# Queries stored once in float32, and split into an upper and a lower part by each visit of the edge stage

## The edit

The query table is 256 columns wide instead of 512 and holds the float32 query. In the first layer ScalarE copies it out of PSUM, and VectorE's subtraction of the rounded part is gone. In the edge stage each visit loads 128 x 256 instead of 128 x 512; ScalarE's copy rounds it into the upper part, and VectorE then subtracts that from the loaded query, in the second group, between its one-hot matrix and its dot products. TensorE and the next load now wait for VectorE's subtraction.

```diff
-    q_tab = nc.dram_tensor("q_tab", (NP, 2 * H), F32, kind="Internal").ap()
+    q_tab = nc.dram_tensor("q_tab", (NP, H), F32, kind="Internal").ap()
...
-        q_out = sb("q_out", [P, OUT, 2 * H], F32R)
+        q_out = sb("q_out", [P, OUT, H], F32)
...
                     if t >= SLOTS:
-                        pe.wait_ge(q_low, t - SLOTS + 1)
+                        pe.wait_ge(q_copied, t - SLOTS + 1)
...
-                def round_q(t):
+                def copy_q(t):
                     act.wait_ge(q_done, t + 1)
                     if t >= OUT:
                         act.wait_ge(q_stored[t % OUT], 16 * (t // OUT))
-                    nc.scalar.copy(q_out[:, t % OUT, 0:H], q_ps[:, t % SLOTS, 0:H]).then_inc(q_high, 1)
+                    nc.scalar.copy(q_out[:, t % OUT, :], q_ps[:, t % SLOTS, 0:H]).then_inc(q_copied, 1)
...
-                def low_q(t):
-                    if 0 <= t < TILES:
-                        dve.wait_ge(q_high, t + 1)
-                        if t >= OUT:
-                            dve.wait_ge(q_stored[t % OUT], 16 * (t // OUT))
-                        nc.vector.tensor_tensor(q_out[:, t % OUT, H:2 * H], q_ps[:, t % SLOTS, 0:H], q_out[:, t % OUT, 0:H], ALU.subtract).then_inc(q_low, 1)
...
-        q_next = sb("q_next", [P, 2 * H], F32)
+        q_next = sb("q_next", [P, H], F32)
...
-                    nc.scalar.copy(q_win[:], q_next[:]).then_inc(q_ready, 1)
+                    nc.scalar.copy(q_win[:, 0:H], q_next[:]).then_inc(q_high_ready, 1)
...
+                def low_queries():
+                    dve.wait_ge(q_high_ready, visit.cur)
+                    nc.vector.tensor_tensor(q_win[:, H:2 * H], q_next[:], q_win[:, 0:H], ALU.subtract).then_inc(q_ready, 1)
...
                                 one_hot(c)
+                                if c == 1:
+                                    low_queries()
                                 dot_rows(c, 0)
```

More of the change, by code:

```diff
@@ L180, in _ @@
                     sp.wait_ge(zero_ready, 1)
-                    sp.dma_start(q_tab[TILES * P:NP, :], zeros[:]).then_inc(zeroed, 16)
+                    sp.dma_start(q_tab[TILES * P:NP, :], zeros[:, 0:H]).then_inc(zeroed, 16)
                     for i, first in enumerate(PAIRS):
@@ L463, in layer0 @@
                              "rstd_ready", "shift_ready"))
-        turned, turned_copied, q_done, kv_done, q_high, q_low, kv_copied = (
-            sem(n) for n in ("turned", "turned_copied", "q_done", "kv_done", "q_high", "q_low", "kv_copied"))
+        turned, turned_copied, q_done, kv_done, q_copied, kv_copied = (
+            sem(n) for n in ("turned", "turned_copied", "q_done", "kv_done", "q_copied", "kv_copied"))
         q_stored, kv_stored = sems("q_stored", OUT), sems("kv_stored", OUT)
@@ L519, in _ @@
                     sp.dma_start(kv_tab[rows(t), :], kv_out[:, t % OUT, :]).then_inc(kv_stored[t % OUT], 16)
-                    sp.wait_ge(q_low, t + 1)
-                    sp.dma_start(q_tab[rows(t), :], q_out[:, t % OUT, :].bitcast(F32)).then_inc(q_stored[t % OUT], 16)
+                    sp.wait_ge(q_copied, t + 1)
+                    sp.dma_start(q_tab[rows(t), :], q_out[:, t % OUT, :]).then_inc(q_stored[t % OUT], 16)
                     if t + len(blank) >= TILES:
@@ L586, in evacuate @@
                     if 0 <= t - 2 < TILES:
-                        round_q(t - 2)
+                        copy_q(t - 2)
                         copy_kv(t - 2)
@@ L635, in _ @@
             def _(dve):
-                def low_q(t):
-                    if 0 <= t < TILES:
-                        dve.wait_ge(q_high, t + 1)
-                        if t >= OUT:
-                            dve.wait_ge(q_stored[t % OUT], 16 * (t // OUT))
-                        nc.vector.tensor_tensor(q_out[:, t % OUT, H:2 * H], q_ps[:, t % SLOTS, 0:H], q_out[:, t % OUT, 0:H], ALU.subtract).then_inc(q_low, 1)
-                def queries(tiles):
-                    for t in tiles:
-                        low_q(t - 3)
                 def scores(g):
@@ L682, in alphas, with mix @@
                                             ALU.mult).then_inc(alpha_ready, 1)
-                def mix(g, meanwhile):
+                def mix(g):
                     n = SIZES[g]
@@ L717, in mix @@
                             last = nc.vector.bn_aggr(mean_var[:, g, i - 5, :], stats[:, t % RING, :])
-                        if i in (2, 6):
-                            queries(meanwhile[i // 4:i // 4 + 1])
                         if i == min(4, n) and EARLY <= g and g + 1 < CHUNKS:
@@ L746, in _ @@
                 nc.vector.memset(ones[:], 1.0).then_inc(ones_ready, 1)
[L747 to L769, removed]
+                scores(0)
+                centre(0)
+                for g in range(CHUNKS):
+                    alphas(g)
+                    mix(g)
+                    invert(g)
+                    shifts(g)
+                    if g < EARLY:
+                        scores(g + 1)
+                        centre(g + 1)
 class Visits:
@@ L842, in edge_stage @@
         attr_landed, idx_landed, q_landed = sems("attr_landed", GROUPS), sem("idx_landed"), sem("q_landed")
-        q_ready, idx_free = sem("q_ready"), sem("idx_free")
+        q_high_ready, q_ready, idx_free = sem("q_high_ready"), sem("q_ready"), sem("idx_free")
         kv_landed = [sems(f"kv_landed{i}_", 2) for i in range(GROUPS)]
@@ L1068, in _ @@
                 preset(act, silu_dot_ready, 3)
-                act.sem_inc(q_ready, 2)
+                act.sem_inc(q_high_ready, 2)
                 for p in range(2):
@@ L1144, in _ @@
                     preset(dve, [s[p] for s in dotted], 2)
+                dve.sem_inc(q_ready, 2)
                 dve.sem_inc(place_ready, 2)
```

## What the kernel has to compute

```python
x = _layernorm(x + layer0)                         # first layer's end
x_norm = _layernorm(x, ln_g, ln_b)
q, k, v = x_norm @ Wq.T + bq, x_norm @ Wk.T + bk, x_norm @ Wv.T + bv
dk = silu(edge_attr @ Wdk.T + bdk)                 # 64 -> 256 for each edge
dv = silu(edge_attr @ Wdv.T + bdv)
attn = sum(q[dst] * k[src] * dk, axis=1)           # dst is sorted
attn = silu(attn) * cosine_cutoff(edge_weight)
agg = segment_sum(v[src] * dv * attn[:, None], dst)
x = _layernorm(x + (x + agg @ Wo.T + bo))
```

## Where the time went without the edit

| | us |
|---|---|
| median of 3 runs | 2398.26 |
| lowest and highest of them | 2386.15, 2399.9 |
| the profiled execution's own time | 2389.06 |
| its span in the profile | 2386.9 |
| TensorE busy | 2208.3 (93%) |
| VectorE busy | 2134.1 (89%) |
| ScalarE busy | 1928.9 (81%) |
| GpSimd busy | 1707.9 (72%) |

### Its profile

One profiled execution on the slowest core, in us unless ns is written; L12 is line 12 of the kernel. 1 busy time (PEld: TensorE's weight loads), 2 busy tenths in 40 slices (PEclk: granted clock), 3 DMA queues, 4 the chain that ended last, 5 costly groups with the idle time before them and its releaser, 6 DMA issues. The chain is left out here.

```text
span 2386.9 us, 50655 instructions
## 1 busy us (share of the span) xinstructions
PE 2208.3 (93%) x12012; PEld 1807.3 (76%) x12012; DVE 2134.1 (89%) x6161; ACT 1928.9 (81%) x4051; POOL 1707.9 (72%) x1791
## 2 busy tenths in 40 slices
PE   6488799999999999999999999999999999999988
PEld 5355488887888888887888888878888888878866
DVE  5378699999999999999999999999999999999967
ACT  2466588888888888888888888888888888888867
POOL 1578577777777777777777777777777777777742
PEclk9799899999999999999999999999999999999999
DMA  8777799999999999999999999999999999999965
GB/s 256 197 196 239 246 282 280 284 282 270 285 284 277 283 281 282 278 282 281 283 278 285 280 282 279 283 277 283 281 283 279 283 278 286 280 273 283 282 194 171
DMA packets 307365, 642.51 MB, mean 269 GB/s; under 512 B 69964, under 2 KB 127680, under 8 KB 307336
## 3 DMA queue, kind: packets, MB, share of 16 engines
q0 software_dynamic: 129840, 418.60, 59.5%
q1 hardware_dynamic: 177496, 223.60, 30.9%
HBM read 583.26 MB, written 58.74 MB: 269 GB/s over the span
## 5 line engine op out<-in xcount | busy, mean ns | idle before, releaser
L958 POOL DMA_INDIRECT e_kv<-kv_tab,e_idx x1568 | 1532.5, 977 | 486.5 <-issue 437.3
L1087 ACT ACTIVATE e_gate_ps<-e_gate_ps 128x1024 f32<-128x1024 f32 x786 | 765.4, 1002 | 244.8 <-PE e_gate_ps L1019 244.6
L1159 DVE TENSOR_TENSOR e_gated<-e_kv,e_gate_ps 128x1024 f32<-128x1024 f32 x788 | 933.2, 1213 | 25.0 <-issue 19.5
L1006 PE MATMUL e_sum_ps<-e_gated,weighed_hot 128*128 128x256 f32 x3168 | 747.9, 379 | 2.1 <-ACT weighed_hot L1103 2.1
L1018 PE MATMUL e_gate_ps<-wd_hi_lo,high 128*128 128x512 f32 x1572 | 639.2, 407 | 91.2 <-DVE e_gated L1159 90.1
L1006 PEld LDWEIGHTS e_sum_ps<-e_gated,weighed_hot 128*128 128x128 f32 x3168 | 599.3, 189 | 98.2 <-ACT weighed_hot L1103 2.7
L1019 PE MATMUL e_gate_ps<-wd_bias,low 128*128 128x512 f32 x1572 | 620.6, 395 | 0.0
L1168 DVE CUSTOM_DVE_ANT_0 e_gated<-e_gated,e_q_ps 128x256 f32<-128x256 f32 x1576 | 573.8, 415 | 0.0
L1103 ACT ACTIVATE weighed_hot<-hot,e_attn 128x128 f32<-128x128 bf16 x1580 | 520.2, 401 | 41.7 <-DVE e_attn L1178 32.9
L1018 PEld LDWEIGHTS e_gate_ps<-wd_hi_lo,high 128*128 128x128 f32 x1572 | 295.8, 188 | 223.0 <-issue 90.6
L1037 PE MATMUL e_q_ps<-q_win,hot_t 128*128 128x256 f32 x1572 | 423.4, 303 | 0.6 <-DVE e_dot L1168 0.6
(11 more groups left out here) (157 smaller groups left out, 1398.1 us busy)
## 6 DMA issues: line engine op xcount, KB each, us to landing
e_attr<-attr_groups_dram SPq DMA_DIRECT2D x784, 128.0 KB
e_q_next<-q_tab SPq DMA_DIRECT2D x98, 256.0 KB
e_kv<-kv_tab,e_idx POOLq DMA_INDIRECT x1568
sum_tab<-e_sums SPq DMA_DIRECT2D x100, 128.0 KB
e_prior<-sum_tab SPq DMA_DIRECT2D x99, 128.0 KB
kv_tab<-l_kv_out SPq DMA_DIRECT2D x49, 256.0 KB, 3.2
q_tab<-l_q_out SPq DMA_DIRECT2D x49, 256.0 KB, 3.3
sum_tab<-zeros SPq DMA_DIRECT2D x25, 256.0 KB, 2.9
```

The lines of the kernel that those rows point to most:

```text
L958: pool.indirect_dma_start(kv[:, k, :], None, kv_tab, bass.IndirectOffsetOnAxis(ap=idx[:, at:at + 1], axis=0)).then_inc(kv_landed[k // G][k ...
L1006: last = nc.tensor.matmul(sum_ps[:, 0:H], weighed_hot[:, c % 2, k, :], gated[:, c * G + k, H:2 * H], start=(c == 0 and k == 0), stop=(c == ...
L1087: nc.scalar.activation(gate_ps[:, 2 * p:2 * p + 2, :], gate_ps[:, 2 * p:2 * p + 2, :], ACT.Silu).then_inc(silu_ready[s][p], 1)
L1159: nc.vector.tensor_tensor(gated[:, pair(s, p), :], kv[:, pair(s, p), :], gate_ps[:, 2 * p:2 * p + 2, :], ALU.mult).then_inc(gated_ready[s] ...
```

## A guess before measuring

VectorE was taken to pace the edge stage. From 2398 us, plus 33 for the added subtractions, minus 6 for the first layer, came 2425; possible hiding made 2420 us likeliest, range 2392 to 2436.

## On the chip

The edit cost 0.83% of the run time.

| | before | changed |
|---|---|---|
| median of 10 runs, us | 2394.91 | 2413.77 |
| lowest and highest, us | 2386.15, 2399.9 | 2405.35, 2418.66 |
| the profiled execution's own time, us | 2389.06 | 2417.18 |
| its span, us | 2386.9 | 2415.4 |

The changed kernel is slower: the ratio is 1.0083, with a 95% interval of 1.0064 to 1.0102, or 18.9 us between the medians.

What follows compares the result with a forecast made beforehand.

Steps and rivals of the forecast that it cites:

- 33 us: Edge stage: one added 128x256 VectorE subtraction per visit, 0.34 us from its start to its successor's, 98 times.
- The length of a visit: Edge stage: one visit was said to take 1800/88 = 20.45 us, with VectorE setting the pace.
- the sum: Whole kernel: 2398 + 33 for the added subtractions - 6 for the first layer = 2425 us.
- Hidden in the wait for TensorE's sums: Edge stage: some added time may hide in VectorE's wait for TensorE's last sums, lowering 2425 to a likeliest 2420 us.
- No wait added, nothing for the halved copy and load: Edge stage: ScalarE's copy ends before VectorE needs it; its 0.25 us saving a visit and the halved load gain nothing.
- The first layer, 6 us back for 49 subtractions less: First layer: removing 49 VectorE subtractions gives back 6 us, as TensorE looks fullest there and waited only 4.4 us.
- The way to the other side: Edge stage: gathers, 16 a visit, really set the pace; the subtraction vanishes in VectorE's idle time, giving 2385 us.

## Looking back

### Why the prediction was right in its time, and where a step missed

The forecast was 2420 us with a range of 2392 to 2436, 22 us above the 2398 us that it started from; measured were 2413.8 us, 18.9 us above the 2394.9 us of the kernel before.

**The main cause of the measured 18.9 us** is the subtraction of 128x256 that VectorE now makes in each of 98 visits, in a stage that VectorE paces. With the subtraction left out of the changed kernel, the edge stage fell by 19.8 us and the time from 2413.8 to 2389.8 us (in another set of runs, with a kernel before slower by 4 us). With it added to the kernel before and nothing else touched, the time rose from 2399.0 to 2426.4 us and the edge stage grew by 31.3 us, 0.32 us a visit. The forecast reckoned 33 us from the 0.34 us between the starts of two operations of that width; measured were 0.335 us. That step was right. The length of a visit was not quite: 1800/88 = 20.45 us took the 88 waits in the stretch for 88 visits, and the trace has 20.57 us in the mean; the sum doesn't use it.

**The step that missed** is the sum's silence on the loop's jump: the forecast took everything else in the visit as unchanged. In fact the 49 subtractions that left the first layer, with their waits, were 91 instructions of VectorE, 695 ahead of the edge loop became 604, and behind the jump to the top of the loop the next instruction started after 0.13 instead of 0.24 us. That gave back 0.12 us in each visit. It is shown by the changed kernel with 91 small memsets ahead of the loop: the visit went from 20.74 to 20.86 us and the stage grew by 10.2 us. So the edge stage got 31 to 33 us slower by the operation and 10 to 12 us faster by the place of its code, 21.3 us in all. That the forecast came within 6.2 us is in part luck. It left out this gain of 10 to 12 us; in its place stood 5 us for hiding, which hardly happened, and 6 us for the first layer, which the runs do not resolve.

**Hidden in the wait for TensorE's sums.** The forecast went from 2425 down to a likeliest 2420 us because some of the added time might hide in that wait. Hardly any did: one such wait was 65.7/88 = 0.75 us before and is 61.5/86 = 0.72 in the changed kernel, and 63.5/86 = 0.74 with the subtraction added to the kernel before, 1 to 3 us over all visits. VectorE itself releases the products that those sums follow, so a later VectorE makes later sums. The correction was in the right direction, mostly for a wrong reason; what was smaller was the stage's growth, by the jump.

**No wait added, nothing for the halved copy and load.** Right. The copy took 394 instead of 607 ns, 0.21 us less (0.25 forecast). In the visit looked at it ended at 1209.99 and VectorE came at 1210.28; TensorE never waited for the operand; and two kernels with the subtraction and the jump of 0.24 us, one with the full load and copy and one with the halved, have stages of 2060.4 and 2060.6 us.

**The first layer, 6 us back for 49 subtractions less.** Not resolved by the runs, but in keeping with them. Two kernels have equal edge stages (2060.6 and 2060.4 us). The one whose first layer had lost its subtractions (the changed kernel with 91 memsets ahead of the loop) took 2421.7 us, and the one that had kept them (the kernel before with the subtraction added) 2426.4, four runs each: 4.7 us, with ranges that overlap (2417.2 to 2428.2 and 2419.1 to 2431.0). In single profiles the layer hides this. VectorE's first gate product started at 282.3 and 286.9 us in the two profiles with the subtractions and at 277.3, 278.1, 281.3, 286.5, 286.8 and 288.3 us in the six without. The last section shows a part of that scatter.

**The way to the other side**, that the gathers pace the stage and would swallow the subtraction, was wrong for this change and holds in part for the reverse. VectorE waited 3.0 us for gathered data before and 0.2 us after. But in a shorter visit the gathers take a part back: without the subtraction VectorE waited 9.9 us for them in 28 places, and a mean visit fell from 20.79 to 20.59 us, not to 20.79 - 0.335 = 20.46. GpSimd waited 35.9 us for VectorE in the same stretch, so neither of the two paces it alone.

### What to carry to other kernels

Moving work from a place where it is done once to one where it is done at every visit is priced by the engine that paces the visits: here 0.335 us of VectorE, 98 times, against 49 operations taken from a layer where their gain is too small to tell from scatter, while halving the bytes and the other engine's copy bought nothing. Price it from start to start of a like operation (0.34 us), not by its duration (0.41 us), since neighbours overlap. When a loop paces a kernel, compare the stretch at its own jump before and after any edit, also an edit far ahead of it: a step of 0.1 us there came with every visit, and a trial of the same loop with padding ahead tells it from the edit's own effect. What a loop's jump still costs can be read by laying the operations across it beside like ones inside the loop: here 1.29 us against 1.13 us from start to start.

### What the runs showed of the hardware

**The time behind a taken jump depends on where the loop lies.** On VectorE it was 0.24 us in five kernels and 0.13 us in three, constant over each kernel's visits, for loops of 88 or 89 instructions; the count of instructions ahead moved it. The Trainium skill, Runtime: NRT & Kernel Launch, section Instruction fetch mechanics, says that each engine's instructions are fetched in blocks of 256 and ahead of need, and that a taken branch to a target outside the two blocks held forces a fetch. The traces show a price that hangs on place, in two levels 0.1 us apart; whether a border of such a block is behind it, no run here shows.

**VectorE can stand still through many GpSimd instructions in a row.** In the first layer GpSimd issues all its gathers first and then has a queue of normalizations from SBUF to SBUF. In the changed kernel's profile it ran 37 of them without a pause, and an addition of two SBUF tensors of 12 elements a partition, otherwise 0.18 us, stood for 19.3 us. The two rows are from the timelines of VectorE and of GpSimd:

```profile
210.21 19.29 DVE L647 TENSOR_TENSOR l_score<-l_by_src,l_by_dst 128x12 f32<-128x12 f32 x1 [3.05 <-issue]
```

```profile
210.18 19.87 POOL L497 TENSOR_SCALAR x_sb<-x_sb,l_rstd,l_shift 128x256 f32<-128x256 f32 x37
```

In the profile of before GpSimd had the same 37 in a row (23.0 us from 203.0 us on), but the longest VectorE operation in it was 5.9 us, and VectorE got many others in between. The stretch between the square roots of two neighbouring groups of tiles took 22.6 us there (202.97 to 225.53) and 32.6 us in the changed kernel (202.13 to 234.70): these 10 us made this execution's first layer the longer one, though it had been 0.8 us ahead up to there. In the other six profiles the longest such operation took from 7.4 us (the changed kernel without the subtraction) to 18.0 us (with 88 memsets). How long VectorE is held thus differs from kernel to kernel, but it does not by itself order the layers' ends, which scatter over 11 us: with a longest hold of 5.9 us VectorE's first gate product started at 282.3 us, with one of 10.7 us (91 memsets ahead) at 278.1 us. Whether it differs between executions of one kernel, single profiles can't tell. The Trainium skill, SBUF — State Buffer, section SBUF: two separate sides, says that VectorE with two SBUF inputs and GpSimd take turns at one pair of ports under an exclusive lock, held for a whole instruction. The trace agrees in that a short VectorE addition stood still while GpSimd worked, but for some 36 instructions of 0.54 us and not for one. No run took GpSimd's work away, so that it is the cause rests on the two rows lying side by side.
